# Mixing products as four 32x32 matmuls on the diagonal quarters of the array, instead of one 128x128 matmul on block-diagonal weights

**Profiler page.** The page is one execution under the profiler, slowest core; times in us unless marked ns, Lnnn a source line. Parts: engine busy times, 40 slices in busy tenths (PEclk is TensorE's granted clock), DMA queues, the critical chain, the costliest instruction groups (busy, mean ns, idle before and its releaser), DMA issues. The chain is left out here.

```text
span 8068.9 us, 207185 instructions
## 1 busy us (share of the span) xinstructions
PE 6328.6 (78%) x84432; PEld 5372.9 (67%) x84432; DVE 6224.1 (77%) x13065; ACT 3156.2 (39%) x4505; POOL 1733.1 (21%) x675
## 2 busy tenths in 40 slices
PE   0028888888888888886187778778777599999999
PEld 0027777777777777775166666566666378888888
DVE  8957777777777777777999999999999845555555
ACT  0024444444444444442044444444444333333333
POOL 4612222222222222220033333333333100000000
PEclk9989999999999999998588788778888799999999
DMA  8845555555555555552022323232232166666665
GB/s 343 334 56 100 100 100 100 100 100 100 100 99 100 97 99 99 100 103 51 32 106 115 118 106 127 106 124 109 115 118 114 69 174 173 168 168 172 168 169 151
DMA packets 925196, 1004.86 MB, mean 125 GB/s; under 512 B 65070, under 2 KB 903342, under 8 KB 903470
## 3 DMA queue, kind: packets, MB, share of 16 engines
q1 hardware_dynamic: 924334, 992.40, 46.4%
HBM read 587.44 MB, written 404.82 MB: 123 GB/s over the span
## 5 line engine op out<-in xcount | busy, mean ns | idle before, releaser
L1452 PEld LDWEIGHTS psX<-HL,SB 128*128 128x128 f16 x24384 | 1016.8, 114 | 598.9 <-issue 558.6
L1452 PE MATMUL psX<-HL,SB 128*128 128x64 f16 x24384 | 1043.1, 217 | 370.8 <-DVE SB L1285 354.6
L844 PE MATMUL psV<-ws,X 128*128 128x96 f16 x24768 | 1115.1, 210 | 234.3 <-issue 121.2
L844 PEld LDWEIGHTS psV<-ws,X 128*128 128x128 f16 x24768 | 1104.7, 100 | 243.6 <-issue 126.5
L803 POOL TENSOR_TENSOR X<-raw_x,X 128x2048 f16<-128x2048 f32 x192 | 683.7, 3561 | 2526.2 <-ACT raw_x L922 2526.2
L1285 DVE COPY SB<-Sc 32x2048 f16<-32x2048 f16 x1024 | 1210.7, 1182 | 15.7 <-ACT Sc L1352 5.0
L1335 ACT ACTIVATE HL<-D 128x1024 f16<-128x1024 f32 x256 | 518.5, 2026 | 1361.6 <-PE psX L1452 1229.1
L1388 POOL TENSOR_TENSOR D<-D,stdp 128x1024 f32<-128x1024 f32 x256 | 545.4, 2130 | 1535.2 <-DVE HL L1275 1535.2
L934 ACT ACTIVATE halves<-psV 128x480 f32<-128x480 f32 (+2 forms) x544 | 312.6, 575 | 1302.5 <-PE psV L844 847.5
L859 PE MATMUL psV<-const,U 128*128 128x128 f32 x4096 | 553.0, 297 | 143.8 <-DVE U L712 117.9
L859 PEld LDWEIGHTS psV<-const,U 128*128 128x128 f32 x4096 | 535.5, 212 | 184.6 <-DVE U L712 122.4
(11 more groups left out here) (277 smaller groups left out, 9821.5 us busy)
## 6 DMA issues: line engine op xcount, KB each, us to landing
raw_x<-in_x SPq DMA_DIRECT2D x1248, 128.0 KB, 5.0
x_in<-in_x SPq DMA_DIRECT2D x32, 4096.0 KB, 12.8
coef<-U SPq DMA_DIRECT2D x128, 1024.0 KB, 8.9
D<-coef SPq DMA_DIRECT2D x64, 2048.0 KB, 12.5
coef<-D SPq DMA_DIRECT2D x64, 2048.0 KB, 7.9
G<-coef SPq DMA_DIRECT2D x128, 1024.0 KB, 10.7
out<-O SPq DMA_DIRECT2D x128, 1024.0 KB, 4.5
raw_x<-in_x SPq DMA_DIRECT2D x160, 48.0 KB, 1.8
```

Source lines behind the costliest of these rows:

```text
L844: mm = pe.matmul(out[:, (j - j0) * NO:(j - j0 + 1) * NO], Xs[xr][:, j, h * P + dx:h * P + dx + P], ws[wr][:, dx], start=(t + dx == 0), sto ...
L1452: mm = pe.matmul(acc[:, :, b], S[:, p, 2 * (HEADS * (f % 2) + b) + q], moving[r][:, 1 - q:3 - q, b], start=(q + t == 0), stop=(q + t == 3))
```

**Timings so far.**

| | before |
|---|---|
| median of 3 runs | 8062.51 us (8049.39 to 8075.44) |
| profiled execution, its own time | 8070.65 us |
| span of the profiled execution | 8068.9 us |
| TensorE matmuls busy | 6328.6 us (78%), 84432 instructions |
| TensorE weight loads busy | 5372.9 us (67%), 84432 instructions |
| VectorE busy | 6224.1 us (77%) |
| ScalarE busy | 3156.2 us (39%) |
| GpSimd busy | 1733.1 us (21%) |
| granted TensorE clock, mean | 0.902 |

**Task.**

```python
def _L1_conv_ref(x, ty, tx, weights_pole1, weights_pole2, weights_residue):
    ...
    alpha = jnp.fft.fft2(x, axes=(-2, -1))
    ...
    A = 1.0 / (omega1[:, None, None, None] - weights_pole1[None])
    Bm = 1.0 / (omega2[:, None, None, None] - weights_pole2[None])
    S = jnp.einsum('ikpq,oikp,xikq->oxik', weights_residue, A, Bm)
    output_residue1 = jnp.einsum('biox,oxik->bkox', alpha, S)
    ...
    x1 = jnp.fft.ifft2(output_residue1, s=(Ny, Nx), axes=(-2, -1)).real
    ...
    return x1 + x2 / Nx / Ny
```

**Modification.** The copies to SB, the buffers SB, their clearing and the semaphores that belonged to them go. `products` reads its weights from the compact table Sc. Each matmul of 128x128 weights becomes four, one for each quarter `a`: 32 partitions of weights, of data and of the accumulator, with the same columns as before. ScalarE's first emptying of a unit and its `high` wait for `mixed`, whose offset grows from 4 to 8. A semaphore increment on TensorE follows the wait for a free accumulator.

```diff
-        SB = [sb16(f"SB{r}", [P, 2, UB, P]) for r in range(2)]
...
-            for r in range(2):
-                dve.memset(SB[r][:].rearrange("p a b c -> p (a b c)").bitcast(mybir.dt.uint32), 0).then_inc(cleared, 1)
...
-            def spread(U, u, x):
-
-                dve.wait_ge(s_low, 4 + 4 * U + 4)
-                dve.wait_ge(mixed, 4 * U + 2 * x + 2)
-                for a in range(4):
-                    ins = dve.tensor_copy(SB[x][32 * a:32 * a + 32, :, :, 32 * a:32 * a + 32],
-                                          Sc[u % 2][32 * a:32 * a + 32, :, UB * x:UB * (x + 1), :])
-                ins.then_inc(s_spread, 1)
-
             def finish(g, s, u, f):
...
-                dve.wait_ge(mixed, 4 + 4 * U + f + 1)
+                dve.wait_ge(mixed, 8 + 4 * U + f + 1)
...
                             low(*nxt, x)
-                            spread(NU * g + u + 1, u + 1, x)
...
-                act.wait_ge(mixed, 4 * (NU * g + u) + 2 * x + 2)
+                act.wait_ge(mixed, 4 + 4 * (NU * g + u) + 2 * x + 2)
...
-                            act.wait_ge(s_spread, 2 * U + 2)
+                            act.wait_ge(mixed, 4 + 4 * U)
...
-            pool.sem_inc(mixed, 4)
+            pool.sem_inc(mixed, 8)
...
             def products(g, s, u, x):
 
                 U = NU * g + u
-                pe.wait_ge(s_spread, 4 + 2 * U + x + 1)
+                pe.wait_ge(s_low, 4 + 4 * U + 4)
                 pe.wait_ge(h_ok, 2 * U + x + 1)
-                hl, S = high_low[x], SB[x]
+                S = Sc[u % 2][:, :, UB * x:UB * (x + 1)]
+                terms = ((0, 0), (0, 1), (1, 0))
                 for f in (2 * x, 2 * x + 1):
                     pe.wait_ge(out_ok, 4 * U + f + 1)
+                    pe.sem_inc(tiles_free, 1)
                     acc = psX[:, f].rearrange("p (c b n) -> p c b n", c=2, b=HEADS)
-                    moving = [hl[:, r, f % 2].rearrange("p c (b n) -> p c b n", n=B) for r in range(2)]
+                    moving = [high_low[x][:, r, f % 2].rearrange("p c (b n) -> p c b n", n=B) for r in range(2)]
                     for b in range(HEADS):
-                        terms = ((0, 0), (0, 1), (1, 0))
-                        if u == 0 and x == 0 and f == 0 and b == 0:
-
-                            for q in range(2):
-                                for t, (p, r) in enumerate(terms):
-                                    pe.matmul(acc[:, q, 0], S[:, p, q], moving[r][:, 1 + q, 0], start=(t == 0), stop=(t == 2))
-                            continue
+                        lone = u == 0 and f == 0 and b == 0
                         for q in range(2):
                             for t, (p, r) in enumerate(terms):
-                                mm = pe.matmul(acc[:, :, b], S[:, p, 2 * (HEADS * (f % 2) + b) + q], moving[r][:, 1 - q:3 - q, b],
-                                               start=(q + t == 0), stop=(q + t == 3))
+                                for a in range(0, P, 32):
+                                    w = S[a:a + 32, p, 2 * (HEADS * (f % 2) + b) + q]
+                                    if lone:
+
+                                        pe.matmul(acc[a:a + 32, q, 0], w, moving[r][a:a + 32, 1 + q, 0], start=(t == 0), stop=(t == 2))
+                                        continue
+                                    mm = pe.matmul(acc[a:a + 32, :, b], w, moving[r][a:a + 32, 1 - q:3 - q, b],
+                                                   start=(q + t == 0), stop=(q + t == 3))
                     mm.then_inc(mixed, 1)
```

More of the change, by code:

```diff
@@ L1188, in mixing_phase @@
         d_stored = [sem(f"d_stored{r}") for r in range(4)]
[L1189 to L1192, removed]
+        ident_in, ident_ok, bd_ok, band_half, back_ok, lifted = (
+            sem(x) for x in ("ident_in", "ident_ok", "bd_ok", "band_half", "back_ok", "lifted"))
+        s_filled, s_high, s_rest, s_low = (sem(x) for x in ("s_filled", "s_high", "s_rest", "s_low"))
+        h_high, h_low, h_ok, raw_ok, mixed, out_ok, rows_ready, tiles_free = (sem(x) for x in ("h_high", "h_low", "h_ok", "raw_ok", "mixed", "out_ok", "rows_ready", "tiles_free"))
         block = ctx.enter_context(nc.Block())
@@ L1240, in _ @@
             dve.tensor_scalar(minus_ident[:], ident[:], -1.0, None, ALU.mult).then_inc(ident_ok, 1)
-            for r in range(2):
-                dve.memset(SB[r][:].rearrange("p a b c -> p (a b c)").bitcast(mybir.dt.uint32), 0).then_inc(cleared, 1)
-            dve.sem_inc(s_spread, 4)
             dve.sem_inc(out_ok, 4)
@@ L1246, in _ @@
             dve.sem_inc(d_stored[3], 16)
-            dve.sem_inc(cleared, 1)
-            dve.wait_ge(cleared, 3)
             def twins(g, s):
@@ L1304, in _ @@
             low(0, 0, 0, 1)
-            spread(0, 0, 0)
-            spread(0, 0, 1)
             def body(g, s, last):
```

**After the run.** The edit cost 17.3% of the run time.

The kernel with the change takes 9458.55 us (median of 3 runs, 9444.98 to 9471.32), against 8062.51 us before: a ratio of 1.1731, 95% interval 1.17 to 1.1762. It is 1,396 us slower.

What follows compares the result with a forecast made beforehand. VectorE's copies bound the mixing stage; without them TensorE would, at 13 to 15.5 us for each of 128 units, with stalls 1,850 to 1,950 us for the stage. Forecast 7,660 us, range 7,500 to 9,450.

Steps and rivals of the forecast that it cites:

- VectorE sets the pace before: Where the change acts, VectorE is busy 296 of 300 us; spreading copies hold it 1,178 us of the mixing stage's 2,300.
- TensorE is the next limit: Mixing stage without the copies: TensorE's four bursts, one after another, 12.5 us a unit undisturbed, against VectorE's about 9 us.
- Four quarters overlap: Mixing products on TensorE: matmuls on four disjoint quarters likeliest overlap, so four cost little more than one did.
- A burst of products at 3 to 4.5 us: TensorE's mixing products, two bursts a unit: 3 to 4.5 us each with the change, against 2.96 us undisturbed before.
- The burst of the coefficients: TensorE's coefficient matmuls in each unit of the mixing stage: one burst, taken at 2.96 us.
- the subtraction: TensorE's subtraction burst in each unit of the mixing stage, taken at 3.59 us.
- the forecast gain: Mixing stage: from about 2,300 us to 1,850 to 1,950 us, a gain of about 400 us.
- The way to the other side: TensorE pairs issue singly, 29 ns apart: burst 11.1 us, unit 28.8, stage 3,690, kernel 9,450; chance of slower 0.39.

**Why the prediction was wrong.**

The cause of the slowdown is the supply of instructions to TensorE. The change raises the products from 96 to 384 pairs of a load and a matmul for each half unit, and TensorE's instructions arrive in packets of 256, some 3.4 to 3.8 us apart when it waits for them. TensorE works off a packet of quarter pairs in 1.2 to 1.9 us and then stands still. Shown by changing the number of weight loads beside the same number of matmuls: with one of three loads left out the kernel took 9,013 us, with two of three left out 8,540 (the low part of the matrices is then missing from the products), with every load doubled 10,853, against 9,459 for the change itself, 3.5 to 3.8 us for each packet more or less. The runs of matmuls between two stops held 153, 192, 85 and, for the change itself, 128: each time 256 instructions.

- VectorE sets the pace before, and the copies are 1,178 us of it: right. They went, and VectorE fell from 296 to 110 us busy in 300.
- TensorE is the next limit: right in the engine, wrong in what of it. It was reckoned by its bursts of matmuls alone (a burst is the 384 products of a half unit), with nothing for fetching their instructions.
- Four quarters overlap: right. In the kernel after 128 pairs run in 1.21 us at 2.4 GHz, 8 ns apart. With the quarters run one after the other the same instructions stood 29 ns apart at that clock, and the kernel took 11,494 us.
- A burst of products at 3 to 4.5 us, and so 13 to 15.5 us a unit: this is the step that failed. In the trace one burst took 8.4 us (5660.65 to 5669.03 us), another 14.3 (5616.20 to 5630.51); the mean is 10.1, in two parts. The matmuls are busy for 1303.5 us of the whole run, in 97,536 / 384 = 254 bursts 5.1 us each. That is already above the term, for the granted clock was 0.60 (5,900 to 6,200 us): 384 pairs take 3.1 us at the 8.0 ns of 2.4 GHz and 5.0 us at the 13.1 ns of 1.2 GHz. Stops of 1269.0 us came on top, 5.0 us each, and the sum had no term for them. The burst of the coefficients, taken at 2.96 us, came to 6.0 (601.3 us busy and 161.4 us of stops, over 128). Two bursts of 10.1 us, 6.0 and 3.59 us for the subtraction are 29.8 us a unit, against the 29.3 measured. An estimate that no run shows, without the stops: at the busy times of this trace (5.1 us twice, 601.3 / 128 = 4.7 for the coefficients, and 3.59) a unit is 18.5 us, against 18.4 before; with the coefficients at 2.96 us as before it is 16.8 us, the stage 2,150 us and the kernel near 7,860 us. So the lower clock alone would have taken a part or all of the forecast gain, and the stops made the loss.
- The way to the other side, pairs that issue one at a time at 29 ns, 9,450 us: the measured 9,459 lies beside it, but by another mechanism. A packet of 128 pairs in some 3.5 us is 27 ns a pair, by chance nearly the 29 ns of serial issue. Had pairs been issued one at a time, they would not stand 8 ns apart within a run, and leaving out loads would have changed nothing; it took 919 us off.
- The forecast of 7,660 us with 58% for faster was on the wrong side; the range ended at 9,450, just below the time. The price of an instruction as such was missing from the sum. The page of before had half of it, 659 packets of 256 TensorE instructions over the run, and the change adds 147,456 instructions, 576 packets, to a stage of 2,350 us. The other half, how fast packets come when TensorE uses them up, had to be measured, but its sign was there: the trace of before has a stop with the releaser "issue" in the middle of a burst, after 77 + 6 + 42 = 125 pairs, nearly a packet.

```profile
5063.41 4.29 PE L1420 MATMUL psG<-T,bd 128*128 128x64 f16 x77 [2.45 <-issue]
5067.52 0.34 PE L1448 MATMUL psX<-HL,SB 128*128 128x32 f16 x6
5067.70 1.39 PE L1452 MATMUL psX<-HL,SB 128*128 128x64 f16 x42
5071.93 2.74 PE L1452 MATMUL psX<-HL,SB 128*128 128x64 f16 x48 [2.84 <-issue]
```

What is not settled: why a packet takes 3.4 to 3.8 us. That it comes from the other traffic is unlikely: the starts of neighbouring instruction packets in the trace of the kernel after, between 4,100 and 7,650 us, lie 3.36 us apart at the 5th percentile and 3.81 at the median, and those with no data packet between them 3.35 and 3.76. The transfer of one packet takes 0.96 us (median of the run), so most of the distance is something else. No run changed it. Nor do these distances make up the whole stage: a unit has 1,736 loads and matmuls, some 6.8 packets, 23 to 26 us at 3.4 to 3.8, of the 29.3. The mean distance is 4.15 us, for 95 of the 853 are longer than 5 us, and what makes these long stays open.

**What to carry to other kernels.**

Count TensorE's instructions as a resource of their own: in this kernel 256 of them, 128 pairs of a load and a matmul, needed some 3.4 to 3.8 us, 27 to 30 ns a pair, though TensorE could work them off in 1.2 to 1.9. In such a case cutting a matmul into quarters that overlap gains nothing; fewer, longer instructions, or one weight load for several matmuls, give time back (3.5 to 3.6 us a packet here). Stops with no visible releaser that come after a fixed number of instructions are the sign to look for.

**What the runs showed of the hardware that was not expected.**

- Pairs of a 32x32 load and a 64-column matmul on four disjoint quarters follow each other every 8.0 ns at a granted clock of 1.00 and, (1.90 - 0.24) / 127, every 13.1 ns at 0.50; on one quarter every 29 and 49 ns (the kernel with one quarter after the other). The Trainium skill, "TensorEngine Tiling (Array Packing)", section "Instruction Overhead", gives each matmul some 60 cycles and advises against tiling where a dimension is already small; at 2.4 GHz that is 25 ns, an estimate from the page. The 29 ns on one quarter fit it, the 8 ns across quarters do not, so the overhead is no price of an instruction whichever quarter it uses.
- TensorE ran at the lower of its two levels while busy without a break: in the kernel with one quarter after the other, 10 us of the stretch 5655 to 5665 were busy at a granted clock of 0.50.
- A second matmul on the same quarter can go on with the weights of the first: with one load for two matmuls the page counts 125,648 loads to 158,160 matmuls, 32,512 fewer.
- The change between 32x32 and 128x128 tiles costs a little over 0.1 us. From the start of a unit's last quarter product to the start of the next 128x128 matmul it is 0.17 us (median, kernel after); before, with 128x128 tiles on both sides, it was 0.03. From a coefficient matmul to the first quarter product it is 0.12 us, where before it was 0.03 at the least. There are four changes in a unit of 29.3 us.
